# Two inverse roots as a GpSimd power, and other engines for the last gate, sum and normalisation

**Profile.** One profiled execution on the slowest core, in us unless ns is written; L12 is line 12 of the kernel. 1 busy time (PEld: TensorE's weight loads), 2 busy tenths in 40 slices (PEclk: granted clock), 3 DMA queues, 4 the chain that ended last, 5 costly groups with the idle time before them and its releaser, 6 DMA issues.

```text
span 189.3 us, 3862 instructions
## 1 busy us (share of the span) xinstructions
PE 168.3 (89%) x1078; PEld 147.2 (78%) x1078; DVE 158.6 (84%) x511; ACT 103.5 (55%) x217; POOL 95.8 (51%) x237
## 2 busy tenths in 40 slices
PE   0589989999999999999999999999999998970593
PEld 0158878889989898879888988989898987960592
DVE  2899999768999879986998699879993897499793
ACT  0721661467716991679356953696269728861140
POOL 4061753472186707680677248643865145099120
PEclk9999999999999999999999999999999999996589
DMA  4788345501000400041002300040002000000205
GB/s 156 188 245 334 113 131 197 164 12 61 0 2 0 160 10 0 0 134 32 0 0 82 84 0 0 5 161 0 0 0 111 2 0 0 3 0 0 111 0 222
DMA packets 6601, 12.86 MB, mean 68 GB/s; under 512 B 1576, under 2 KB 2744, under 8 KB 6592
## 3 DMA queue, kind: packets, MB, share of 16 engines
q1 hardware_dynamic: 6592, 12.76, 20.2%
HBM read 8.56 MB, written 4.19 MB: 67 GB/s over the span
## 4 chain that ended last, share of the span: by engine, by line
PE 36%; POOL 24%; issue 21%; DVE 10%; POOLq 2%; DMA 2%; ACT 1%; SPq 1%; DVEq 0%; ACTq 0%
PE bank L265 6%; PE bank L266 6%; PE bank L267 6%; POOL h_lo L1022 5%; POOL x_all L1017 5%; PE bank L383 3%; POOL newt L999 3%; POOL newt L995 3%; POOL newt L997 3%; PE bank L371 3%; POOL rstd L1001 3%; PE bank L439 2%; DMA wqv_raw<-in_L_cond_Wq 2%; PE bank L354 2%; PE bank L362 2%
## 5 line engine op out<-in xcount | busy, mean ns | idle before, releaser
L995 POOL TENSOR_TENSOR newt<-rstd 128x4 f32<-128x4 f32 x42 | 8.9, 212 | 38.3 <-DVE rstd L533 36.2
L877 ACT ACTIVATE k_exp<-k_exp,k_bias 128x512 f32<-128x512 f32 x16 | 11.4, 716 | 29.7 <-DVE k_bias L605 29.7
L265 PE MATMUL bank<-wqv_hi,xT_hi 128*128 128x512 f32 x64 | 25.5, 399 | 0.0
L267 PE MATMUL bank<-wqv_hi,xT_lo 128*128 128x512 f32 x64 | 25.2, 394 | 0.0
L266 PE MATMUL bank<-wqv_lo,xT_hi 128*128 128x512 f32 x64 | 25.2, 394 | 0.0
L1017 POOL TENSOR_TENSOR x_all<-x_all,bo_all 128x1024 f32 (+1 forms) x8 | 19.1, 2386 | 4.4 <-DVE xhat L583 2.3
L610 DVE TENSOR_REDUCE q_max<-bank 128x8 f32<-128x256 f32 x32 | 13.5, 420 | 8.1 <-PE bank L271 7.4
L889 ACT ACTIVATE y_sb<-y_sb,y_bias,rstd 128x256 f32<-128x256 f32 x28 | 14.5, 591 | 9.5 <-POOL y_bias L1012 9.5
L1022 POOL TENSOR_TENSOR h_lo<-h_full,h_hi 128x512 fp32r<-128x512 f32 x12 | 15.3, 1294 | 7.2 <-ACT h_hi L912 7.2
L383 PE MATMUL bank<-att,qT 128*128 128x132 f32 x128 | 15.9, 277 | 0.5 <-DVE att L628 0.5
L371 PE MATMUL bank<-v_sb,k_sb 128*128 128x128 f32 x128 | 15.7, 276 | 0.0
(11 more groups left out here) (135 smaller groups left out, 482.9 us busy)
## 6 DMA issues: line engine op xcount, KB each, us to landing
x_all<-in_x SPq DMA_DIRECT2D x7, 512.0 KB, 3.3
out<-x_all SPq DMA_DIRECT2D x7, 512.0 KB, 2.8
mask_raw<-in_mask_BxSx_fk SPq DMA_DIRECT2D x8, 256.0 KB, 3.5
w_emb<-in_L_cond_W_emb SPq DMA_DIRECT2D x1, 1024.0 KB, 8.7
x_all<-in_x SPq DMA_DIRECT2D x2, 256.0 KB, 2.7
out<-x_all SPq DMA_DIRECT2D x2, 256.0 KB, 2.1
wk_raw<-in_L_cond_Wk SPq DMA_DIRECT2D x1, 256.0 KB, 3.2
wqv_raw<-in_L_cond_Wq SPq DMA_DIRECT2D x1, 256.0 KB, 3.5
```

The source lines that it names most:

```text
L265: nc.tensor.matmul(out_ap, lhsT=s_hi, rhs=m_hi, start=c == 0, stop=False)
L267: ins = nc.tensor.matmul(out_ap, lhsT=s_lo, rhs=m_hi, start=False, stop=c == C - 1 and last is None)
L995: nc.gpsimd.tensor_tensor(work[:], rstd[:], rstd[:], ALU.mult).then_inc(step_sem, 1)
```

**Timings so far.**

| | before |
|---|---|
| time, median of 3 runs (lowest, highest) | 193.25 us (193.2, 194.57) |
| span of the profiled execution | 189.3 us |
| busy: TensorE, VectorE, ScalarE, GpSimd | 168.3, 158.6, 103.5, 95.8 us |
| start: TensorE's bias row (L439); VectorE's first normalisation (L583) | 6.65 to 10.22 us; 7.72 to 9.10 us |
| gate on VectorE, 128x512 (L700), mean | 747 ns |
| high part on ScalarE, 128x512 (L912), in the tail | 0.62 and 0.63 us |
| granted clock of TensorE, 146 to 167, 167 to 175, 175 to 189 us | 1.00, 0.78, 0.74 |

**Computes.**

```python
def _ln(x, w, b):
    m = jnp.mean(x, axis=-1, keepdims=True)
    v = jnp.mean((x - m) ** 2, axis=-1, keepdims=True)
    return (x - m) * jax.lax.rsqrt(v + EPS) * w + b

xn = _ln(x, ln_w, ln_b)
q = xn @ Wq + bq
k = xn @ Wk + bk + (1.0 - src_mask) * -1000000.0
q = jax.nn.softmax(q.reshape(b, t, h, dh), axis=-1)
k = jax.nn.softmax(k.reshape(b, t, h, dh), axis=1)
v = ((xn @ Wv + bv) * src_mask).reshape(b, t, h, dh)
att = jnp.einsum('bnhd,bnhl->bhdl', k, v)
y = jnp.einsum('bnhd,bhdl->bnhl', q, att).reshape(b, t, d)
emb_out = (jax.nn.silu(emb) @ W_emb + b_emb)[:, None, :]
scale, shift = jnp.split(emb_out, 2, axis=2)
hh = _ln(y, ln2_w, ln2_b) * (1.0 + scale) + shift
hh = jax.nn.silu(hh) @ W_out + b_out
return x + hh
```

**Modification.** Each inverse root becomes an addition of EPS and one power with exponent -0.5, both on GpSimd; the seed on VectorE and all Newton steps go. In the last step the gate of the sequence before moves from GpSimd to VectorE, the output sum of the sequence two before moves from ScalarE (copy) and GpSimd (sum) to VectorE, and the last normalisation moves from VectorE to ScalarE, with its factors from GpSimd.

On VectorE, in `last_step`:

```diff
                 normalise_y_with_statistics(i)
-                for stage in y_stages(i):
-                    stage()
-                dve.wait_ge(seed2, i + 1)
-                for stage in newton_stages(3 * NEWTON - 1, var2, rstd2, newt2, rstd2_ready):
-                    stage()
-                last_yhat(i)
+                average_y(i)
+                gate_h(i - 1, 0)
+                gate_h(i - 1, 1)
+                add_out(i - 2, 0, O_BANKS_THIRD_LAST)
+                add_out(i - 2, 1, O_BANKS_THIRD_LAST)
                 last_z(i, 1)
```

On ScalarE, in `last_step`:

```diff
                 modulate(i - 1, 0)
                 modulate(i - 1, 1)
-                copy_late_o(0)
-                copy_late_o(1)
                 split_hi_h(i - 1, late_h_hi)
+                normalise_y(i)
```

On GpSimd, where the function `newton` goes:

```diff
+            def inverse_root(n, mv, var, rstd, averaged, var_ready, ready):
+                await_then(pool, averaged, n * 2 + 2)
+                nc.gpsimd.tensor_scalar(var[:], mv[:, :, 1], EPS, 1.0, ALU.add, ALU.mult).then_inc(var_ready, 1)
+                pool.wait_ge(var_ready, n + 1)
+                nc.gpsimd.tensor_tensor(rstd[:], var[:], minus_half[:], ALU.pow).then_inc(ready, 1)
...
+            def root_y(n):
+                inverse_root(n, mv2, var2, rstd2, ln2_step, var2_ready, rstd2_ready)
                 pool.wait_ge(rstd2_ready, n + 1)
                 nc.gpsimd.tensor_tensor(mean_rstd[:], mv2[:, :, 0], rstd2[:], ALU.mult).then_inc(mean_rstd_ready, 1)
                 await_then(pool, mean_rstd_ready, n + 1)
                 nc.gpsimd.tensor_scalar(y_bias[:], mean_rstd[:], -1.0, None, ALU.mult).then_inc(y_bias_ready, 1)
...
+            root_x(0)
             prepare_mask(0, again=False)
...
             step(B - 2, stats=False)
-            for c in range(C):
-                gate_late_h(B - 2, c)
+            root_y(B - 1)
             rest_of_h(B - 2, late_h_hi, late_h_lo)
-            for b in range(2):
-                add_late_out(B - 3, b)
             rest_of_h(B - 1, h_full=last_h_full, chunks=1)
```

More of the change, by code:

```diff
@@ L34 @@
 LOWEST = -3.0e38
-RSQRT_MAGIC = 0x5F3759DF
-NEWTON = 3
-NEWTON_OPS = 4
+ROOT = -0.5
 def block(nc, x, cond, mask, ln_w, ln_b, Wq, bq, Wk, bk, Wv, bv, W_emb, b_emb, ln2_w, ln2_b, W_out, b_out, out):
@@ L120, in block @@
         mask_raw, mask_add = sb("mask_raw", [P, S]), sb("mask_add", [P, T, P])
[L121 to L125, removed]
+        stats1, mv1, var1, rstd1 = sb("stats1", [P, T, 6]), sb("mv1", [P, T, 2]), sb("var1", [P, T]), sb("rstd1", [P, T])
+        stats2, mv2, var2, rstd2 = sb("stats2", [P, T, 6]), sb("mv2", [P, T, 2]), sb("var2", [P, T]), sb("rstd2", [P, T])
+        minus_half = sb("minus_half", [P, T])
         xhat = sb("xhat", [P, T, D])
@@ L142, in block @@
         last_h_full, last_h_tanh = sb("last_h_full", [P, C, S]), sb("last_h_tanh", [P, C, S])
-        late_o = sb("late_o", [P, 2, 2 * D])
         x_in, half_x_in, mask_in, stored = sem("x_in"), sem("half_x_in"), sem("mask_in"), sem("stored")
@@ L152, in block @@
         cols_mm, cols_ready = sem("cols_mm"), sem("cols_ready")
-        w_hi_ready, w_lo_ready, newton_step = sem("w_hi_ready"), sem("w_lo_ready"), sem("newton_step")
+        w_hi_ready, w_lo_ready = sem("w_hi_ready"), sem("w_lo_ready")
         bias_col_mm, bias_row_mm, bias_step, bias_ready = (
@@ L162, in block @@
             sem("yT_mm"), sem("o_mm"))
-        ln1_step, seed1, xhat_ready, xT_lo_ready = sem("ln1_step"), sem("seed1"), sem("xhat_ready"), sem("xT_lo_ready")
+        ln1_step, xhat_ready, xT_lo_ready = sem("ln1_step"), sem("xhat_ready"), sem("xT_lo_ready")
         k_masked, k_step, k_bias_ready = sem("k_masked"), sem("k_step"), sem("k_bias_ready")
@@ L167, in block @@
         k_low_ready, rsum_ready, att_ready = sem("k_low_ready"), sem("rsum_ready"), sem("att_ready")
-        y_rsum_ready, y_ready, ln2_step, seed2 = sem("y_rsum_ready"), sem("y_ready"), sem("ln2_step"), sem("seed2")
+        y_rsum_ready, y_ready, ln2_step = sem("y_rsum_ready"), sem("y_ready"), sem("ln2_step")
         h_ready, out_ready = sem("h_ready"), sem("out_ready")
@@ L174, in block @@
             sem("qT_ready"), sem("tanh_ready"), sem("h_hi_ready"))
-        mask_ready, newton1_step, rstd1_ready, newton2_step, rstd2_ready, yhat_ready, h_lo_ready, x_biased = (
-            sem("mask_ready"), sem("newton1_step"), sem("rstd1_ready"), sem("newton2_step"), sem("rstd2_ready"),
+        mask_ready, var1_ready, rstd1_ready, var2_ready, rstd2_ready, yhat_ready, h_lo_ready, x_biased = (
+            sem("mask_ready"), sem("var1_ready"), sem("rstd1_ready"), sem("var2_ready"), sem("rstd2_ready"),
             sem("yhat_ready"), sem("h_lo_ready"), sem("x_biased"))
         mean_rstd_ready, y_bias_ready = sem("mean_rstd_ready"), sem("y_bias_ready")
-        late_o_copied, late_gate_step, late_out_ready = sem("late_o_copied"), sem("late_gate_step"), sem("late_out_ready")
         passed = sem("passed")
@@ L242, in _ @@
                 store(n - 3)
[L243 to L246, removed]
+            for n in (B - 3, B - 2):
+                sp.wait_ge(out_ready, 2 * n + 2)
+                store(n)
             for b in range(2):
-                sp.wait_ge(out_ready, 2 * (B - 2) + b + 1)
+                sp.wait_ge(out_ready, 2 * (B - 1) + b + 1)
                 tiles = slice(b * T // 2, (b + 1) * T // 2)
@@ L490, in last_step @@
                 project_out_half(0, O_BANKS_SECOND_LAST, late_h_hi, late_h_lo)
-                pe.wait_ge(late_o_copied, 2)
+                pe.wait_ge(out_ready, 2 * (i - 2) + 2)
                 project_out_half(1, O_BANKS_SECOND_LAST, late_h_hi, late_h_lo)
@@ L517, in average @@
             def average(n, stats, mv, step_sem):
-                await_then(dve, step_sem, n * 4 + 1)
+                await_then(dve, step_sem, n * 2 + 1)
                 for t in range(T):
@@ L521, in average @@
                 ins.then_inc(step_sem, 1)
[L523 to L559, removed]
             def x_statistics(n, halves=False):
@@ L570, in x_statistics, with average_x, average_y @@
                 ins.then_inc(ln1_step, 1)
[L572 to L578, removed]
+            def average_x(n):
+                average(n, stats1, mv1, ln1_step)
+            def average_y(n):
+                average(n, stats2, mv2, ln2_step)
             def normalise_x(n):
@@ L669, in normalise_y_with_statistics @@
                 y_statistics(n, T - 1)
[L671 to L675, removed]
             def last_z(n, c):
@@ L766, in step @@
                 first, second = number == 0, number == 1
-                x_stage, y_stage = x_stages(i + 2), y_stages(i)
                 shift_q(i, 0)
@@ L784, in step @@
                     x_statistics(i + 2)
-                    x_stage[0]()
+                    average_x(i + 2)
                 if not first:
                     gate_h(i - 1, 0)
-                if stats:
-                    x_stage[1]()
                 normalise_att(i)
-                if stats:
-                    x_stage[2]()
                 rest_of_xT(i + 1)
-                if stats:
-                    x_stage[3]()
                 normalise_y(i)
@@ L801, in step @@
                 mask_k(i + 1, 0)
-                y_stage[0]()
+                average_y(i)
                 mask_k(i + 1, 1)
-                y_stage[1]()
                 shift_k(i + 1)
-                y_stage[2]()
                 bias_k(i + 1)
-                y_stage[3]()
             def last_step(i):
@@ L836, in _ @@
             x_statistics(0, halves=True)
-            for stage in x_stages(0):
-                stage()
+            average_x(0)
             copy_cols()
-            dve.wait_ge(seed1, 1)
-            for stage in newton_stages(0, var1, rstd1, newt1, rstd1_ready):
-                stage()
             normalise_x(0)
@@ L851, in _ @@
             x_statistics(1)
-            for stage in x_stages(1):
-                stage()
+            average_x(1)
             for c in range(C):
@@ L931, in step @@
                 exp_k(i + 1)
-            def copy_late_o(b):
-                act.wait_ge(o_mm, 2 * (B - 3) + b + 1)
-                nc.scalar.activation(late_o[:, b, :], bank[O_BANKS_THIRD_LAST[b]][:, :], ACT.Copy).then_inc(late_o_copied, 1)
             def last_step(i):
@@ L984, in prepare_mask, with root_x @@
                                         ALU.add, ALU.mult).then_inc(mask_ready, 1)
[L986 to L998, removed]
-                    nc.gpsimd.tensor_scalar(work[:], work[:], -0.5, 1.5, ALU.mult, ALU.add).then_inc(step_sem, 1)
-                    pool.wait_ge(step_sem, done * steps + at + 3)
-                    ins = nc.gpsimd.tensor_tensor(rstd[:], rstd[:], work[:], ALU.mult)
-                    ins.then_inc(step_sem if s < NEWTON - 1 else ready_sem, 1)
-            def newton_x(n):
-                newton(n, var1, rstd1, newt1, seed1, newton1_step, rstd1_ready)
-            def newton_y(n):
-                newton(n, var2, rstd2, newt2, seed2, newton2_step, rstd2_ready)
```

(22 more changed lines are left out.)

**Predicted.** The prediction took TensorE to set the pace between start and tail, so the tail decides: last transposes at 173.8 instead of 179.35 us save 5.5 us, start and loop nothing. It forecast 187.8 us, between 186.2 and 190.0 us.

**Effect.** Run time went down by 4.1%.

The changed kernel takes 185.91 us (median of 4 runs, 184.87 to 187.69) against 193.22 us for the kernel before (4 runs, 192.97 to 194.57): 7.3 us less, a ratio of 0.9588 with a 95% interval of 0.9519 to 0.9656. The ratio goes by runs in the fast state; the slowest run of the changed kernel, 187.69 us, counts as slow, and it is the one that was profiled. The prediction was 187.8 us, with 186.2 us as the low end.

The account below looks back on a forecast made before the run.

Parts of the forecast that it names:

- neither inverse root stands in TensorE's way in the loop: Loop: TensorE busy 20.98 of 21.00 us, so shorter VectorE and GpSimd chains bring at most some tenths of a microsecond.
- its chain was long because of the passes beside it: Tail: a Newton operation on 512 numbers takes 1.19 us beside GpSimd passes (2.49 us for both); those waits go.
- The tail's sum of 5.5 us: Tail: the last transposes end near 173.8 us instead of 179.35 us, 5.5 us earlier.
- what follows keeps its length: Tail: everything after the last transposes takes as long as before, so the 5.5 us gain carries through to the end.
- the earlier root at the start brings nothing: Start: TensorE's bias row ends at 10.22 us, after the first normalised tokens (9.10 us), so no gain.
- The rival, a power of 8 us: Tail: an element-by-element power puts the transposes 2 us later, end 195 us; slower by over 1% had chance 0.04.

**Why the prediction was wrong, and where it was right.**

The main cause of the measured 7.3 us is twofold. In the profiles, the tail gave 3.85 us (last averages to end, 20.30 to 16.45 us), because the last root and normalisation no longer stand beside GpSimd's gate and remainder passes and the gates run on VectorE meanwhile. The loop gave 2.92 us (19.79 to 19.33 us a step), because the first layer norm's root no longer holds back what follows it on GpSimd. With the new tail alone the kernel took 189.02 us; with the first layer norm's root alone as a power it took 189.88 us; with the second root alone in the steps it took 193.18 us, no gain at all. Where the remaining 0.6 us of the 7.3 us lie is not shown; start and tail vary between executions.

- **The step that failed: "neither inverse root stands in TensorE's way in the loop".** The forecast allowed some tenths of a microsecond for the whole loop, its sum nothing; the loop gave 2.92 us. The step was read from a busy share of 20.98 us in a window of 21.00 us. Such a share does not show these waits: the ends of the matmuls are modelled and overlap what follows, so that a wait of 0.42 us a step appeared as 0.26 us of idle time or none. The distance from one k-v product to the next (19.8 us) against the same work without a wait (19.2 us) showed it, and ScalarE's waits for the y bias in the same stretch of the kernel before (8.8 us in 5 waits) pointed there. So did the chain that ended last on the page before: 36% of the span on TensorE and 24% on GpSimd, Newton steps among it; after the change it was 85% on TensorE.
- **What held the loop.** On GpSimd the first root's Newton steps stood ahead of two remainder passes and of the second root. They put the passes beside VectorE's shift of the key bias, which took 1.25 us in place of 0.16 us, and the second root's seed stood behind that shift on VectorE; so the normalised y came late to TensorE. With one Newton step for the first root in place of three, and no power, the passes came 2.7 us earlier, the y bias was ready 15.1 to 15.3 us after the step's k-v product instead of 15.5 to 15.8 us, and the step fell by 0.40 us to 19.39 us, with all seeds still on VectorE. Shortening the second root alone brought the y bias to 12.9 to 13.1 us, but GpSimd's mask pass then fell beside the normalisation of x; with the shift held as well, VectorE's output sum ended 0.7 to 0.9 us later, and TensorE waited for it in place of y. The first root's GpSimd time counts for both: with six idle powers put behind the first root of the changed kernel, the sum came late again and the mean step rose to 19.75 us, of which one step of 20.49 us makes a good part (the others 19.51 to 19.62 us). With five idle powers the mean hardly moved (19.36 us).
- **Right in part: the tail gave more than the loop, and its chain was long because of the passes beside it.** Twelve operations of seed and Newton took 7.8 us beside GpSimd's passes and 2.34 us without them. But the chain was not all: with the last root by Newton on VectorE ahead of both gates, the chain took those 2.34 us and the kernel 189.31 us, since TensorE then waited 2.78 us for the gated product's remainders.
- **The tail's sum of 5.5 us was too large by 1.65 us in the profile.** It put the end of the last transposes 4.8 us after the averages, and they ended at 5.63 us, 0.8 us later. The power was put at 0.5 us and measured 1.36 us in the tail (1.04 us elsewhere), the addition ahead of it 0.44 us; the bias was there 2.8 us after the averages, not 2.0 us. The other 0.9 us stand against "what follows keeps its length", and they depend on the execution. From the transposes' end to the end of the span it went from 9.95 to 10.82 us. TensorE's idle time before the transposes shrank from 8.26 to 3.36 us, but in the profile of the change it came out of it at the lower clock all the same (granted 0.50 from 175 to 180 us before, 0.58 there after, where 0.50 is the level of 1.2 GHz). The matmuls of the second-last output stood 0.21 us apart until 181.69 us before and until 179.18 us after, and 0.12 us from there on: 12 of the 24 were slow before, 20 after. With six idle powers in the loop and the same tail, the granted clock in that window was 0.93, only 4 of the 24 stood 0.21 us or more apart, and the stretch was 9.9 us, as before the change. The four profiles with the new tail have 15.5 to 16.45 us from the averages to the end, so the tail's gain is 3.85 to 4.8 us.
- **Right, as far as is shown: the earlier root at the start brings nothing.** The bias row on TensorE ended at 10.35 us (10.22 us before), well after the normalised tokens (8.23 us, 9.10 us before). That the first k-v product came 3.3 us later in the profile after goes with the granted clock (0.87 and 0.78 from 15 to 20 and from 20 to 25 us, against 1.00), which fell between 15 and 25 us also in three kernels that keep nearly all of the old start.
- **The rival, a power of 8 us, did not come.** At 1.04 us for 512 numbers it costs about as much as four or five of the small operations it replaces.

The forecast came within 1.9 us of the measured time partly by luck: it had 1.65 us too much in the tail and 2.92 us too little in the loop, and 0.6 us are not located. The new tail alone and the first root alone add up to more (4.5 + 3.3 = 7.8 us from the first product on) than the change gave (6.7 us). Some 0.8 us of this lie in the loop, whose step is 19.19 us with the first root alone and 19.33 us with the whole change; part of it may be chance, since the very same loop took 19.24 us a step with another tail.

**What to carry to other kernels.**

Measure a pipelined loop by the distance from one matmul group to the same group a step later, and compare the spacing inside it with groups that follow without a wait; a busy share of 99% is no proof that TensorE sets the pace, and a chain that ended last with a quarter of its time on another engine speaks against it. Look at what a shortened operation pushes forward in its engine's order: a pass on GpSimd that moves earlier or later can land on, or leave, a tiny VectorE operation that TensorE ends up waiting for. And try the parts of a change singly: here the root that stood behind the visible wait gave the loop nothing, and the other gave it all. Last, look at single steps beside their mean, and at the clock of each execution beside its time.

**What the runs showed of the hardware.**

- A VectorE operation on two numbers a partition took 1.25 us beside a GpSimd pass over 512 numbers a partition (1.27 us) and 0.16 us without one; it ended when the pass ended, also when the pass was moved (0.92, 0.40 and 1.21 us). The Trainium skill, "SBUF — State Buffer", section "Who interferes with whom", says that a VectorE instruction with two SBUF inputs contends with a GpSimd instruction that reads SBUF. It also calls the port pair that the two share an exclusive lock. The traces of this case agree: the shift, which reads two operands from SBUF, lasted until the running pass was over.
- The same happened at the start to a one-partition operation of 512 numbers: 0.68 us before GpSimd's pass over x, 2.75 us beside it (the pass took 2.43 us). It fell on the pass in seven of the nine profiles, and not in those of the kernel before and of the changed kernel with six powers more, which have the earliest first k-v products (25.57 and 26.66 us). How much of the start's spread is this is not shown: in six of the seven the granted clock fell too, and the seventh, without that fall, has its first product at 27.20 us.
- A GpSimd power of 128x4 numbers took 1.04 us, and 0.98 us in a row of five (4.91 us); a multiplication of the same size took 0.20 us.
